# ScalarE's place for the turned rows and the rsqrt guess, and VectorE's part in the last slots of a cross-attention and tree-FFN kernel

**Profiler page.** The page is one execution under the profiler, slowest core; times in us unless marked ns, Lnnn a source line. Parts: engine busy times, 40 slices in busy tenths (PEclk is TensorE's granted clock), DMA queues, the critical chain, the costliest instruction groups (busy, mean ns, idle before and its releaser), DMA issues.

```text
span 229.6 us, 3542 instructions
## 1 busy us (share of the span) xinstructions
PE 214.6 (93%) x1113; PEld 174.3 (76%) x1113; DVE 152.7 (66%) x377; ACT 143.2 (62%) x294; POOL 138.0 (60%) x131
## 2 busy tenths in 40 slices
PE   7888888999999899999999989999989999999983
PEld 6876776887888567778888667878867878888862
DVE  2558876796667894776679777685686537555522
ACT  3436663664834777586456697575568675888861
POOL 4391808588654757965546575178466812989850
PEclk9999999999999999999999999999999999999999
DMA  6999000039200000774300001962100039540001
GB/s 190 341 292 328 4 0 3 17 79 196 83 12 1 0 0 20 168 152 91 96 0 0 0 4 41 227 158 64 34 0 0 0 90 201 143 91 0 4 0 46
DMA packets 19171, 18.24 MB, mean 79 GB/s; under 512 B 1360, under 2 KB 18032, under 8 KB 19152
## 3 DMA queue, kind: packets, MB, share of 16 engines
q1 hardware_dynamic: 18960, 17.83, 31.4%
q10 hardware_dynamic: 192, 0.18, 0.3%
HBM read 16.56 MB, written 1.44 MB: 78 GB/s over the span
## 4 chain that ended last, share of the span: by engine, by line
PE 66%; DVE 17%; ACT 9%; issue 5%; DVEq 1%; POOL 0%; POOLq 0%
PE hid_ps L630 7%; PE hid_ps L628 7%; PE hid_ps L629 7%; PE mlp_ps L658 6%; PE mlp_ps L659 6%; PE mlp_ps L664 6%; DVE gated L1149 4%; ACT masked_hi L850 3%; ACT w_raw L872 2%; DVE x_norm L1006 2%; PE mlp_ps L484 2%; PE turn_ps L542 2%; PE hid_ps L637 2%; PE turn_ps L694 2%; PE turn_ps L543 2%
## 5 line engine op out<-in xcount | busy, mean ns | idle before, releaser
L461 POOL TENSOR_TENSOR masked_lo<-gated,masked_hi 128x512 fp32r<-128x512 f32 x76 | 97.3, 1292 | 60.2 <-ACT gated L856 59.2
L850 ACT ACTIVATE masked_hi<-gated 128x512 fp32r<-128x512 f32 x76 | 47.8, 630 | 50.6 <-DVE gated L1149 50.6
L1149 DVE SCALAR_TENSOR_TENSOR gated<-hid_ps,b_col,w_raw 128x512 f32<-128x512 f32 x76 | 55.9, 747 | 29.3 <-PE hid_ps L630 25.6
L856 ACT ACTIVATE gated<-gated 128x512 f32<-128x512 f32 x76 | 47.0, 618 | 0.0
L658 PE MATMUL mlp_ps<-masked_hi,w_hi 128*128 128x512 f32 x96 | 41.0, 427 | 0.0
L628 PE MATMUL hid_ps<-x_hi,w_hi 128*128 128x512 f32 x96 | 38.9, 405 | 0.0
L629 PE MATMUL hid_ps<-x_lo,w_hi 128*128 128x512 f32 x96 | 37.9, 395 | 0.0
L664 PE MATMUL mlp_ps<-masked_lo,w_hi 128*128 128x512 f32 x96 | 37.9, 395 | 0.0
L630 PE MATMUL hid_ps<-x_hi,w_lo 128*128 128x512 f32 x96 | 37.9, 395 | 0.0
L659 PE MATMUL mlp_ps<-masked_hi,w_lo 128*128 128x512 f32 x96 | 37.9, 394 | 0.0
L436 POOL TENSOR_TENSOR w_lo<-w_raw,w_hi 128x1024 fp32r<-128x1024 f32 x6 | 14.2, 2382 | 14.6 <-DVE sel_both L1276 6.1
(11 more groups left out here) (145 smaller groups left out, 321.1 us busy)
## 6 DMA issues: line engine op xcount, KB each, us to landing
w_raw<-leaf_rows_dram SPq DMA_DIRECT2D x38, 256.0 KB, 4.5
w_raw<-w_dram SPq DMA_DIRECT2D x6, 512.0 KB, 7.9
ctx_sb<-ctx_dram SPq DMA_DIRECT2D x4, 256.0 KB, 5.9
out_dram<-x_all SPq DMA_DIRECT2D x3, 256.0 KB, 2.3
x_all<-x_dram SPq DMA_DIRECT2D x2, 256.0 KB, 4.4
x_all<-x_dram SPq DMA_DIRECT2D x1, 512.0 KB, 9.9
sel_raw<-sel_rows_dram SPq DMA_DIRECT2D x1, 432.0 KB, 9.1
leaf_rows_dram<-sel_raw SPq DMA_DIRECT2D x4, 96.0 KB, 1.7
```

Of the source, the lines that this page charges most:

```text
L461: nc.gpsimd.tensor_tensor(masked_lo[:, s % BUFFERS], gated[n % GATED_BUFFERS][:], masked_hi[:, s % BUFFERS].bitcast(F32), ALU.subtract).th ...
L850: nc.scalar.activation(masked_hi[:, s % BUFFERS], source, ACT.Relu).then_inc(masked_hi_done, 1)
L856: nc.scalar.activation(buf, buf, ACT.Relu).then_inc(gated_relu_done, 1)
L1149: nc.vector.scalar_tensor_tensor(gated[n % GATED_BUFFERS][:], hid_ps[s % HID_BANKS][:], b1_col[:, s:s + 1], masks[load % MASK_BUFFERS][:, ...
```

**Old kernel.**

| what | value |
|---|---|
| median (lowest to highest) | 231.95 us (231.39 to 232.11) |
| the profiled execution, its own time | 231.35 us |
| its span | 229.6 us |
| TensorE products busy | 214.6 us, 93% |
| VectorE, ScalarE, GpSimd busy | 152.7, 143.2, 138.0 us |
| granted TensorE clock | full in all 40 slices |
| chain that ended last, by engine | PE 66%, DVE 17%, ACT 9%, issue 5% |
| a 512-column product, from its start to that of the next | 0.23 us |
| mean of L850, L856, L1149, L461 (one slot's relus, mask, low part) | 630, 618, 747, 1292 ns |

**Task.**

```python
x = x + cross_attention(layernorm(x), ctx)  # 16 x 128 x 128; top 9 lags of an FFT correlation, softmax, V
y = layernorm(x)
q, k, v = fff(y, q_tree), fff(y, k_tree), fff(y, v_tree)
# fff: each row walks a tree of depth 4 (score = y @ node_w + node_b, right if >= 0) to one of
#      16 leaves; out = relu(y @ w1[leaf] + b1[leaf]) @ w2[leaf] + b2[leaf], 64 hidden units a leaf
x = x + softmax(q @ k.T / sqrt(128)) @ v     # for each of the 16 sequences
```

**Change tried.** On ScalarE the guess of the reciprocal root (`guess_rstd`) and the copy of the turned rows (`take_x2`) stand ahead of `relu_hi` in their slots, where they stood behind it. In the last group the low parts of the last two slots are made by VectorE with one instruction each from the gated units and the high part, and those two slots' full relus are left out; GpSimd no longer has them. In the last group the scores come in slot 17 (18 before) and the maximum in slot 19 (20 before), and in group 1 the scores come in slot 19 (18 before). The last group's probabilities are turned after the last slot's outputs, and VectorE, not ScalarE, copies them.

```diff
--- before.py
+++ after.py
@@ -47,6 +47,9 @@
              residual=10, mean1=10, rstd1=11, norm1=13, xturn=14, split=15, route=16, decide=17, path=18, select=19,
              x=5, q=7, prod=(8, 9), corr=11, top=14, less8=15, scores=18, smax=20,
              ninth2=18, ninth2_off=21, weigh2=22)
+
+LAST = dict(LATER, scores=17, smax=19)
+AT = (FIRST, dict(LATER, scores=19), LATER, LAST)
 AHEAD = 4
 BUFFERS = 6
 HID_BANKS = 3
@@ -118,7 +121,13 @@
 
 HALF_TREE = PAIRS // 2
 MASK_BUFFERS, GATED_BUFFERS = 3, 3
+
+LAST_STEPS = 2
 MASKED = masked_steps()
+
+
+def is_last(g, s):
+    return g + 1 == GROUPS and s >= STEPS - LAST_STEPS
 
 
 def plain_steps(g, s):
@@ -258,6 +267,7 @@
         leaf_bf_done, leaves_stored = sem("leaf_bf_done"), sem("leaves_stored")
         masks_in = [sem(f"masks_in{i}") for i in range(MASK_BUFFERS)]
         gated_done, gated_relu_done, gated_lo_done = sem("gated_done"), sem("gated_relu_done"), sem("gated_lo_done")
+        last_lo_done = sem("last_lo_done")
         x_in = [sem(f"x_in{i}") for i in range(3)]
         ctx_in = [sem(f"ctx_in{i}") for i in range(GROUPS)]
 
@@ -464,7 +474,7 @@
             norm_x(2)
             for g in range(GROUPS):
                 for s in range(STEPS):
-                    if MASKED[g, s] is not None:
+                    if MASKED[g, s] is not None and not is_last(g, s):
                         subtract_high(g, s)
                 if g + 1 < GROUPS:
                     take_leaves(g + 1)
@@ -659,6 +669,8 @@
                 nc.tensor.matmul(dst[:], w2_lo[:, tree, pair], masked_hi[:, buf], start=False, stop=False)
                 if MASKED[g, s] is None:
                     pe.wait_ge(masked_lo_done, plain_steps(g, s))
+                elif is_last(g, s):
+                    pe.wait_ge(last_lo_done, s - (STEPS - LAST_STEPS) + 1)
                 else:
                     pe.wait_ge(gated_lo_done, MASKED[g, s])
                 last = nc.tensor.matmul(dst[:], w2_hi[:, tree, pair], masked_lo[:, buf], start=False,
@@ -710,7 +722,7 @@
             def group(g):
                 j = g + 1 if g + 1 < GROUPS else None
                 i = g + 2 if g + 2 < GROUPS else None
-                at = FIRST if g == 0 else LATER
+                at = AT[g]
                 for s in range(STEPS):
                     if s + AHEAD < STEPS:
                         hidden_units(g, s + AHEAD)
@@ -738,9 +750,9 @@
                             correlate(i)
                     if g > 0 and s == 1:
                         attend(g - 1)
+                    leaf_outputs(g, s)
                     if g + 1 == GROUPS and s == STEPS - 1:
                         turn_probs(g)
-                    leaf_outputs(g, s)
                     if s == at["scores"]:
                         attention_scores(g)
                     if j is not None and s in (STEPS - AHEAD, STEPS - AHEAD + 1):
@@ -851,7 +863,7 @@
 
             def relu_full(g, s):
                 n = MASKED[g, s]
-                if n is not None:
+                if n is not None and not is_last(g, s):
                     buf = gated[n % GATED_BUFFERS][:]
                     nc.scalar.activation(buf, buf, ACT.Relu).then_inc(gated_relu_done, 1)
 
@@ -879,10 +891,15 @@
             def group(g):
                 j = g + 1 if g + 1 < GROUPS else None
                 i = g + 2 if g + 2 < GROUPS else None
-                at = FIRST if g == 0 else LATER
+                at = AT[g]
                 for s in range(STEPS):
                     if g == 0 and s == 1:
                         lag_exps(1)
+                    if j is not None:
+                        if s == at["mean1"]:
+                            guess_rstd(1, j + 1)
+                        if s == at["xturn"]:
+                            take_x2(j)
                     if s + AHEAD < STEPS:
                         relu_hi(g, s + AHEAD)
                     if j is not None and s in (STEPS - AHEAD, STEPS - AHEAD + 1):
@@ -890,10 +907,6 @@
                     if j is not None:
                         if s == at["turn"]:
                             take_lag_weights(j)
-                        if s == at["xturn"]:
-                            take_x2(j)
-                        if s == at["mean1"]:
-                            guess_rstd(1, j + 1)
                     if s == PAIRS:
                         take_output(g, 0)
                     if s == 2 * PAIRS:
@@ -905,8 +918,6 @@
                             lag_exps(i)
                     if s == at["smax"] + 1:
                         softmax_exps(g)
-                    if g + 1 == GROUPS and s == STEPS - 1:
-                        take_probs(g)
                     if s + AHEAD < STEPS:
                         relu_full(g, s + AHEAD)
                 take_output(g, 2)
@@ -1161,6 +1172,13 @@
                                                masked_hi[:, buf].bitcast(F32), ALU.max,
                                                ALU.subtract).then_inc(masked_lo_done, 1)
 
+            def last_low_part(s):
+                n = MASKED[GROUPS - 1, s]
+                dve.wait_ge(masked_hi_done, STEPS * (GROUPS - 1) + s + 1)
+                nc.vector.scalar_tensor_tensor(masked_lo[:, s % BUFFERS], gated[n % GATED_BUFFERS][:], 0.0,
+                                               masked_hi[:, s % BUFFERS].bitcast(F32), ALU.max,
+                                               ALU.subtract).then_inc(last_lo_done, 1)
+
             def softmax_max(g):
                 dve.wait_ge(scores_ps, g + 1)
                 step.mark(nc.vector.tensor_reduce(s_max[:], by_seq(turn[1]), AX.X, ALU.max))
@@ -1179,6 +1197,8 @@
             def last_attention_out():
                 dve.wait_ge(probs_done, BATCH)
                 k = step.mark(nc.vector.reciprocal(s_rsum[:], s_sum[:]))
+                dve.wait_ge(probsT_ps, GROUPS)
+                nc.vector.tensor_copy(probsT, by_seq(turn[1])).then_inc(probsT_done, 1)
                 dve.wait_ge(v_half_turned_ps[1], 1)
                 nc.vector.tensor_copy(v_sb[:, 2:4], by_seq(hid_ps[1])[:, 2:4]).then_inc(v_half_turned[1], 1)
                 step.wait(dve, k)
@@ -1244,6 +1264,8 @@
                             found = ninth_lag(i)
                     if s == at["smax"]:
                         softmax_max(g)
+                    if is_last(g, s):
+                        last_low_part(s)
                     if i is not None:
                         if s == at["ninth2_off"]:
                             dropped = drop_ninth(found)
```

**Effect.** Run time went down by 1.2%.

The changed kernel takes 229.13 us (228.87 to 229.44) beside 231.99 us for the kernel before: the ratio is 0.988, 95% interval 0.9865 to 0.9895, a gain of 2.9 us. The forecast was 227.95 us, a gain of 4.0, with a range from 227.1 to 229.6.

What follows compares the result with a forecast made beforehand. TensorE, 93% busy, was taken to set the time, so only its waits could be won: 3.3 us in the groups plus 1.3 us at the end, 4.6 us, less 0.6 us, gives 4.0 us, or 227.95 us, between 227.1 and 229.6.

Steps and rivals of the forecast that it cites:

- the 3.3 us forecast for it: Groups 0 to 2: sum of TensorE waits expected to go, 1.4 and 0.2 us, 0.9 us and 0.8 us.
- the 0.6 us taken off: Deduction from 4.6 us because TensorE, released in one place, may meet another engine later, above all in group 0.
- TensorE sets the time, and only its waits can be won: Whole kernel: TensorE is 93% busy at full clock, so only time in which it stands still can be won back.
- The end, 1.3 us from the last slot following at once: Last group: the last slot's products follow at once, so the copy of v's tree begins at 222.45, not 223.72: 1.3 us.
- The copy of the turned rows, 1.4 and 0.2 us in groups 0 and 1: Routing product's waits for ScalarE's copy, groups 0 and 1: gone, as the copy ahead of the relu starts when turning ends.
- The scores of group 1, 0.8 us: Group 1: the scores' 0.8 us wait for the lag exponentials is covered by later scores and an earlier VectorE there.
- Moved ahead, the guess is ready when VectorE leaves its mask, about 1 us sooner, which covers the 0.9 us: Group 2: guess ahead of the relu comes about 1 us sooner, covering the turning's 0.9 us wait for the normalised rows.

Runs made afterwards that it cites:

- the end alone: Changed kernel with ScalarE's order as before and group 1's scores back in slot 18, keeping the last group's changes: 230.26 us beside 231.45, ratio 0.9942.
- the groups' part alone: Kernel before plus guess and turned-rows copy ahead of the relu and group 1's scores in slot 19, end as before: 230.40 us beside 231.45, ratio 0.9949.

**Why the prediction was right in its direction and off in its size.**

The main cause of the measured 2.9 us: the new end gives 1.3 us, and the copy of the turned rows ahead of the relu, with the later scores of group 1, would give some 2.7 more, but the earlier guess takes 1.2 to 1.6 of them away, because VectorE's normalisation then stands still for longer behind GpSimd's subtractions. With the guess alone put back the kernel took 227.57 us (0.9826 of the kernel before, where the change has 0.988). Given a normalisation that doesn't stall, the kernel before gains 2.1 us and the changed one 4.2: the stall grew by 2.1 us, about what the groups' part, 1.2 us when tried alone, falls short of the 3.3 us forecast for it. That 229.13 us still lies in the forecast range is owed to the end, to the 0.6 us taken off and to the width of the range, and not to the groups.

- **TensorE sets the time, and only its waits can be won: right.** With the normalisation in a form that doesn't stall, the changed kernel took 224.63 us, 4.2 less; at the turning and the routing, where TensorE had lost 3.7 us from start to start, it lost nothing any more.
- **The end, 1.3 us from the last slot following at once: right.** The copy of v's tree began 1.13 us behind slot 22's last product, where it had been 2.42, a difference of 1.29, and the end alone measured a ratio of 0.9942, 1.3 us. VectorE's two low parts and its copy of the probabilities were in time.
- **The copy of the turned rows, 1.4 and 0.2 us in groups 0 and 1, since the copy "can start when the turning ends": group 1's wait went, but that start failed and left a third of group 0's.** In group 0 the product's wait shrank from 1.4 to 0.5 us. The copy, at 79.49 us, came 1.7 us behind the start of the turning's last pass, as ScalarE still had to finish the relus of the slot ahead, whose mask VectorE made only after the held normalisation. The wait was 0.5 us with the guess put back too (normalisation 2.13 us) and was gone where the normalisation took 1.11 or 1.39 us. What the copy won in group 0, 0.9 us with the guess put back, the early guess cut to 0.2: the normalisation took 3.04 us in place of 2.14, ended 6.9 us behind the variance in place of 6.3, and gave TensorE a new wait of 0.5 us by the list.
- **The scores of group 1, 0.8 us: the wait is gone, but that the group's gain, 1.06 us against 1.0 forecast, came out is luck.** With the guess put back the group gained 1.7 us, and the stall took 0.6 of it. Whether the later slot or the earlier exponentials ended the wait was not tried by itself.
- **"Moved ahead, the guess is ready when VectorE leaves its mask, about 1 us sooner, which covers the 0.9 us": this step failed.** The first half held in group 2: the normalisation started 2.9 us behind the variance and not 4.0. (The 164.85 us taken for the variance is a misreading: the row's 0.04 us is the instruction's share of the chain, and it ran from 164.81 to 165.25. The logarithm began at 166.47 in the timeline. The 1 us is right all the same, as VectorE idled 1.03 us for the guess.) The second half took the normalisation's duration as given. The four instructions took 3.62 us in place of 2.10, ended 0.4 us later behind the variance, TensorE's 0.9 us wait stayed, and a second one came. Group 2 became 0.65 us longer. Some 0.45 us of that is not this step's, since the kernel with the groups' part alone, the same up to there, shows 45.34 us for the group against 45.79; in the profiled run of the changed kernel VectorE waited 1.9 us for a mask's load there, beside 1.5 us, which may be the reason.

The mechanism, as the runs show it: VectorE's normalisation is a plain fp32 `tensor_scalar` from SBUF to SBUF, and in every trace here it stands still while GpSimd runs a subtraction that reads and writes SBUF: one that starts beside a subtraction, well ahead of its end, ends about 0.08 us behind it. Alone it takes 0.34 us. Beside three subtractions back to back, four took 3.62 us. With the subtractions cut to two columns the four took 1.11 us and the kernel 224.47 us. With GpSimd at full work and the instruction in the form that also writes out a sum, they took 0.40 us each, and the kernel 224.63 us. (That form wrote other values than the normalised rows; its time alone counts here.) The masks, which VectorE reads from one bank of PSUM and one tile of SBUF, take 0.75 us beside GpSimd's work and without it. The Trainium skill, SBUF - State Buffer, section Who interferes with whom, has the rule that these numbers bear out: VectorE in a two-port mode and GpSimd lock a shared pair of ports for a whole instruction, and the one that comes second "fully blocks". It also says that `tensor_scalar` with an accumulator output has no such mode, which agrees with the 0.40 us here. That the plain form ran in a two-port mode is not shown by any run.

Why an earlier guess makes the stall longer, read in group 2: with the guess late, VectorE idles 1.0 us, then does two masks in a row, and GpSimd, fed by them, is left with a gap of 0.74 us into which normalisations fall. With the guess early the masks come sooner, the three subtractions stand back to back, and a normalisation is through only when the subtraction beside it ends, one per 1.3 us (0.90, 1.33 and 1.30 us in group 2, and 0.33 for the last, when GpSimd stands still). In groups 0 and 1 the earlier guess brought the normalisation's start forward by only 0.26 and 0.02 us, since VectorE then had to wait for TensorE's next hidden units, but GpSimd's gap fell to 0.21 and 0.4 us, and two of the four were held in place of one. The trace had shown this before the change: three normalisations of a group took 0.34 us each and the fourth, beside a subtraction, 1.34 us (1.37 in group 0). The take-off of 0.6 us for meetings with other engines had the right sign and a third of the size.

What stays open: how a correct normalisation in a form that doesn't stall would run was not tried. Nor was the early guess taken out of a kernel without the stall, so whether it is worth 1 us there by itself isn't shown.

**What to carry to other kernels.**

- Where an instruction's longest duration is several times its median, it may be waiting inside: find what runs beside it before moving it, as an earlier start may land it where the other engine leaves no gaps. Here, in group 2, a start 1.1 us sooner ended 0.4 us later.
- Add up what a wait costs from start to start of the engine that sets the time. Here the list of waits showed 2.5 us at two places, the starts showed 3.7, and 4.4 us could be won.
- On an engine that works in order, put a short instruction whose inputs are ready ahead of one that waits, but try each such move alone: of the two here, the copy won and the guess lost 1.2 to 1.6 us.

**What the runs showed of the hardware that was not expected.**

- Even the four-column `tensor_scalar` for the variance is held: 0.44 to 0.55 us beside a subtraction, 0.17 us where the subtractions were cut short. The trace books the stall as the instruction's own busy time: VectorE's busy time rose from 152.7 to 157.8 us with the change, of which 3.1 us are the longer stall in the normalisations and 2.1 us the work that came from GpSimd and ScalarE at the end.
- `tensor_scalar` with a written sum on 128 columns of fp32 took 0.40 us, one every 0.33 us with its readout of 0.08 us in the shadow of the next, against 0.34 us and one every 0.26 us for the plain form: the four take 0.28 us more alone (1.39 against 1.11) and 0.7 to 2.2 us less beside GpSimd.
